# Two running sums for the routed tiles, and the output made from them at the end

### Which function is being tuned?

```python
x = x + ga * attention(layernorm(x) * (1 + ca) + sa)        # x is 8 x 1024 x 256; ga, gb: one row of 256 for each of 8 batches
h = layernorm(x) * (1 + cb) + sb
shared = silu(h @ w1.T) * (h @ w2.T) @ w3.T                  # hidden size 1024
scores = sigmoid(h @ router_w.T)
top_idx = top_k(scores + bias, 2)                            # 2 of 8 experts for each token
routed = sum over the 2 experts e: gate_e * (silu(h @ w12_e[:256].T) * (h @ w12_e[256:].T)) @ w3_e.T
x = x + gb * (shared + routed)                               # |gb| is at least 0.25
```

### What was edited?

There are now two arrays `sum0` and `sum1` in HBM; tile i adds into array i mod 2 and waits for tile i - 2. The base store goes into `sum0`, and `sum1` is zeroed in the first batch. A tile's output is scaled by the expert's gate alone, on VectorE from PSUM; the transposes of the one-hot columns, the matmuls that spread gb, and ScalarE's two scaled copies of a tile are gone. The base is x / gb (GpSimd scales x half a batch at a time by the reciprocal) plus the shared part, and the output is (sum0 + sum1) * gb, half a batch at a time: two loads, two VectorE passes, a store, 14 of them placed among the last tiles and two behind them. The tiles run in plain order, round 0 and then round 1. W_SCALE is folded into gb. The diff, cut to its core:

```diff
-ALONE = 7
-MIXED = TILES[1] - ALONE
-ORDER = [(0, i) for i in range(TILES[0] - MIXED)]
-ORDER += [x for i in range(MIXED) for x in ((0, TILES[0] - MIXED + i), (1, i))]
-ORDER += [(1, i) for i in range(MIXED, TILES[1])]
+ORDER = [(r, i) for r in range(2) for i in range(TILES[r])]
...
+FIRST += ((28, "zero", 0), (35, "zero", 1), (40, "zero", 2), (44, "zero", 3), (49, "zero", 4), (54, "zero", 5), (62, "zero", 6), (66, "zero", 7), (70, "zero", 8))
...
         def sums_of(engine, i):
 
-            engine.wait_ge(added[ORDER[i][0]], (ORDER[i][1] + 1) * ADDED)
+            engine.wait_ge(added[i % 2], (i // 2 + 1) * ADDED)
...
+        ZEROED = 16 * (B + 2)
+
+        OUT_FROM = TILES[0] + 1
+        OUT_EARLY = 2 * (B - 1)
...
+                    elif kind == "zero":
+                        sp.wait_ge(zeros_made, 1)
+                        if at[0] < B:
+                            sp.dma_start(sum_v[1][at[0]], zeros).then_inc(zeroed, 16)
+                        else:
+                            for p in range(2):
+                                sp.dma_start(spare_v[p], zeros[:, 0:RT, :]).then_inc(zeroed, 16)
...
-            def copy_out(b0, b1):
-                sp.dma_start(out[b0:b1].rearrange("b (p t) d -> p b (t d)", p=P),
-                             acc_dram[b0 * T:b1 * T, :].rearrange("(b p t) d -> p b (t d)", p=P, t=NT)).then_inc(out_done, 16)
-
-            last = ORDER.index((0, TILES[0] - 1))
+            def load_sums(m):
+                c = m % 4
+                if m >= 4:
+                    sp.wait_ge(out_sent[c], m // 4 * 16)
+                t = slice(4 * (m % 2), 4 * (m % 2) + 4)
+                for p, buf in enumerate((halves_a, halves_b)):
+                    sp.dma_start(buf[c], sum_v[p][m // 2][:, t, :]).then_inc(sums_in[c], 16)
+
+            def store_out(m):
+                sp.wait_ge(out_made, m + 1)
+                t = slice(4 * (m % 2), 4 * (m % 2) + 4)
+                sp.dma_start(out_v[m // 2][:, t, :], halves_a[m % 4]).then_inc(out_sent[m % 4], 16)
+
+            sp.wait_ge(up_full, at_up(B - 1, UPS - 1))
+            sp.wait_ge(gb_stored, 16)
+            sp.dma_start(gb_rows.rearrange("p t d -> p (t d)"), gb_dram.to_broadcast([P, B * D])).then_inc(gb_rows_in, 16)
             for i in range(END_STEPS + 4, ALL_TILES):
                 load_tile(i)
-                if i >= last + 3:
-                    if i == last + 3:
-                        sums_of(sp, last)
-                    copy_out(i - last - 3, i - last - 2)
-            for b in range(ALL_TILES - last - 3, B - 1):
-                copy_out(b, b + 1)
+                m = i - 4 - OUT_FROM
+                if m == 0:
+                    sums_of(sp, TILES[0] - 2)
+                    sums_of(sp, TILES[0] - 1)
+                    sp.wait_ge(part_done, 16 * (2 * B + 2))
+                if m >= 2:
+                    store_out(m - 2)
+                if m >= 0:
+                    load_sums(m)
+            for m in range(ALL_TILES - 4 - OUT_FROM, OUT_EARLY):
+                store_out(m - 2)
+                load_sums(m)
+            store_out(OUT_EARLY - 2)
+            store_out(OUT_EARLY - 1)
+            sums_of(sp, ALL_TILES - 2)
             sums_of(sp, ALL_TILES - 1)
-            copy_out(B - 1, B)
-            sp.wait_ge(out_done, 16 * B)
+            for m in range(OUT_EARLY, 2 * B):
+                load_sums(m)
+            for m in range(OUT_EARLY, 2 * B):
+                store_out(m)
+            for c in range(4):
+                sp.wait_ge(out_sent[c], 16 * (2 * B // 4))
 
...
             def add_tile(i):
 
-                r, n = ORDER[i]
-                pool.wait_ge(part_done, 16 * (2 * B + 2 * r))
+                pool.wait_ge(part_done, 16 * (2 * B + 2 * ORDER[i][0]))
+                pool.wait_ge(zeroed, ZEROED)
                 pool.wait_ge(y_ready, at_tile(i))
-                if n:
-                    pool.wait_ge(added[r], ADDED * n)
+                if i >= 2:
+                    sums_of(pool, i - 2)
                 for t in range(RT):
-                    gp.indirect_dma_start(acc_dram, bass.IndirectOffsetOnAxis(ap=tile_id[i % 4][:, t:t + 1], axis=0),
-                                          tile_out[i % 2][:, t, :], None, compute_op=ALU.add).then_inc(added[r], 16)
+                    gp.indirect_dma_start(sum_dram[i % 2], bass.IndirectOffsetOnAxis(ap=tile_id[i % 4][:, t:t + 1], axis=0),
+                                          tile_out[i % 2][:, t, :], None, compute_op=ALU.add).then_inc(added[i % 2], 16)
 
             def low(f, k):
-            def add_rest(f, k):
-
-                pool.wait_ge(out_scaled, at_down(f, k))
-                gp.tensor_tensor(norm[:, k % NT, :], norm[:, k % NT, :], x_sb[:, k % NT, :], ALU.add).then_inc(out_ready, 1)
+            def scale_x(f, h):
+
+                pool.wait_ge(norm2_ready, at_half(f, h))
+                apart(pool)
+                x = x_sb[:, 4 * h:4 * h + 4, :]
+                gp.tensor_tensor(x, x, gates[:, 1, :].unsqueeze(1).to_broadcast([P, 4, D]), ALU.mult).then_inc(x_scaled, 1)
 
...
                     elif kind == "hid":
                         low(f, at[0])
-                    elif kind == "down" and at[1] == PARTS_OF["down"] - 1:
-                        add_rest(f, at[0])
+                    elif kind == "ln":
+                        scale_x(f, at[0])
 
...
+            gp.memset(zeros, 0.0).then_inc(zeros_made, 1)
...
             def tile_hide(i):
                 if i >= 2:
                     act.wait_ge(y_full, at_tile(i - 2))
-                    act.wait_ge(y_ready, at_tile(i - 2))
                 act.wait_ge(tile_mixed, at_tile(i))
                 sc.activation(tile_hidden[i % 2][:, 0, :, :].rearrange("p h n -> p (h n)"), tile_silu[i % 2], ACT.Copy).then_inc(tile_high, 1)
-                act.wait_ge(gate_ready, at_tile(i))
-                act.wait_ge(scale_full, at_tile(i))
-                for t in range(RT):
-                    last = sc.activation(tile_scale[i % 2][:, t * D:(t + 1) * D], pv[:, t * D:(t + 1) * D], ACT.Copy, scale=tile_gate[i % 4][:, t:t + 1])
-                last.then_inc(scale_ready, 1)
 
...
             def take_down(f, v, k):
-                if k == 0:
-                    dve.wait_ge(gb_row_in, f * 16 + 16)
+                if k % 4 == 0:
+                    dve.wait_ge(x_scaled, at_half(f, k // 4))
                     apart(dve)
-                if k % 4 == 0:
 
                     dve.wait_ge(row_low, at_half(f, k // 4))
                     apart(dve)
                 dve.wait_ge(down_full, at_down(f, k + 1))
-                vec.tensor_tensor(norm[:, k % NT, :], buffer_of(v, ("down", k))[:, 0:D], gates[:, 1, :], ALU.mult).then_inc(out_scaled, 1)
+                vec.tensor_tensor(norm[:, k % NT, :], buffer_of(v, ("down", k))[:, 0:D], x_sb[:, k % NT, :], ALU.add).then_inc(out_ready, 1)
 
...
-                chain(vec.tensor_scalar(gb16[0:B, :], guard[:, 0, 1, :], GB_SCALE, None, ALU.mult), base)
-                chain(vec.scalar_tensor_tensor(gb_low, guard[:, 0, 1, :], GB_SCALE, gb16[0:B, :], ALU.mult, ALU.subtract), base)
-                chain(vec.tensor_scalar(guard[:, 0, 1, :], guard[:, 0, 1, :], 1.0 / W_SCALE, None, ALU.mult), base)
+                chain(vec.tensor_scalar(gb_sb, guard[:, 0, 1, :], 1.0 / W_SCALE, None, ALU.mult), base)
+                chain(vec.reciprocal(guard[:, 0, 1, :], gb_sb), base)
                 chain(vec.tensor_copy(guard[:, 1, 0, :], mod_rest[:, D:2 * D]), base)
...
             def out_tile(i, of):
                 if i >= 2:
                     sums_of(dve, i - 2)
-                dve.wait_ge(scale_ready, at_tile(i))
+                dve.wait_ge(gate_ready, at_tile(i))
                 dve.wait_ge(y_full, at_tile(i))
-                vec.tensor_tensor(tile_out[i % 2].rearrange("p t d -> p (t d)"), of[:, 0:RT * D], tile_scale[i % 2], ALU.mult).then_inc(y_ready, 1)
+                vec.tensor_tensor(tile_out[i % 2], of[:, 0:RT * D].rearrange("p (t d) -> p t d", t=RT),
+                                  tile_gate[i % 4].unsqueeze(2).to_broadcast([P, RT, D]), ALU.mult).then_inc(y_ready, 1)
+
+            def make_out(m):
+                c = m % 4
+                if m == 0:
+                    dve.wait_ge(gb_rows_in, 16)
+                dve.wait_ge(sums_in[c], (m // 4 + 1) * 32)
+                vec.tensor_tensor(halves_a[c], halves_a[c], halves_b[c], ALU.add).then_inc(sum_made, 1)
+                dve.wait_ge(sum_made, m + 1)
+                vec.tensor_tensor(halves_a[c], halves_a[c], gb_rows[:, m // 2, :].unsqueeze(1).to_broadcast([P, 4, D]), ALU.mult).then_inc(out_made, 1)
...
+                if 0 <= i - 1 - OUT_FROM < OUT_EARLY:
+                    make_out(i - 1 - OUT_FROM)
+            for m in range(ALL_TILES - 1 - OUT_FROM, 2 * B):
+                make_out(m)
...
                 last.then_inc(tile_full, 1)
-
-                if i >= 1:
-                    pe.wait_ge(scale_ready, at_tile(i - 1))
```

(102 more changed lines are left out.)

18 lines of the change are left out of this document (6 added, 12 removed).

### What did one profiled run look like?

The page is one execution under the profiler, slowest core; times in us unless marked ns, Lnnn a source line. Parts: engine busy times, 40 slices in busy tenths (PEclk is TensorE's granted clock), DMA queues, the critical chain, the costliest instruction groups (busy, mean ns, idle before and its releaser), DMA issues.

```text
span 2416.2 us, 52525 instructions
## 1 busy us (share of the span) xinstructions
PE 2132.4 (88%) x18306; PEld 1104.0 (46%) x18306; DVE 1601.5 (66%) x4422; ACT 1162.8 (48%) x1656; POOL 824.1 (34%) x906
## 2 busy tenths in 40 slices
PE   5788889998988998999889988999998999998985
PEld 2223334443434443344334343434345767676663
DVE  6797787778767866787678677776873654333432
ACT  0565554544444544444445444545554554545542
POOL 1111242333233331323232323232332666554543
PEclk7779999999999998999999999999999999999997
DMA  3244011111202010202020102010366554445574
GB/s 114 67 136 121 20 56 30 42 50 35 55 18 77 18 58 6 82 15 57 13 72 15 57 16 70 15 57 15 105 167 213 84 104 87 75 85 86 92 160 110
DMA packets 117052, 166.28 MB, mean 69 GB/s; under 512 B 14640, under 2 KB 94520, under 8 KB 116672
## 3 DMA queue, kind: packets, MB, share of 16 engines
q1 hardware_dynamic: 88192, 124.48, 18.1%
q0 software_dynamic: 28608, 38.36, 9.2%
HBM read 69.54 MB, written 75.94 MB: 60 GB/s over the span
## 4 chain that ended last, share of the span: by engine, by line
PE 51%; DVE 21%; issue 10%; DMA 6%; POOL 4%; ACT 4%; SPq 2%; another core or an unknown queue 1%; DVEq 0%; POOLq 0%; ACTq 0%
PE bank L1710 10%; DVE bank L1203 7%; PE bank L1762 6%; DVE max_part L1195 5%; PE bank L1736 5%; DMA acc<-arena,feat 5%; PE bank L1625 5%; PE misc L1696 4%; PE bank L1673 4%; PE bank L1649 3%; ACT arena L984 3%; PE bank L1753 2%; POOL acc L869 2%; PE pv L1696 2%; PE bank L1635 2%
## 5 line engine op out<-in xcount | busy, mean ns | idle before, releaser
L984 ACT ACTIVATE arena<-bank 128x1024 f32<-128x1024 f32 (+1 forms) x640 | 593.9, 935 | 530.2 <-PE bank L1673 503.5
L1203 DVE CUSTOM_DVE_ANT_0 bank<-bank,mask 128x512 f32<-128x512 f32 (+3 forms) x1024 | 473.2, 521 | 129.8 <-PE bank L1649 117.9
L1710 PE MATMUL bank<-feat_parts,ffn_sb 128*128 128x512 f16 x1536 | 388.7, 403 | 34.5 <-ACT arena L984 14.0
L800 POOL TENSOR_SCALAR_AFFINE_SELECT arena<-arena 128x512 f32<-128x512 f32 x256 | 168.5, 663 | 655.8 <-ACT arena L984 655.8
L1195 DVE TENSOR_REDUCE max_part<-bank 128x2 f32<-128x1024 f32 x256 | 312.6, 1221 | 37.4 <-PE bank L1649 35.7
L869 POOL DMA_INDIRECT acc<-arena,feat x156 | 244.3, 1566 | 259.8 <-DMA acc<-arena,feat 98.1
L1673 PE MATMUL bank<-arena 50*128 50x256 f16 (+1 forms) x2560 | 246.9, 273 | 71.5 <-DVE max_part L1195 22.0
L1649 PE MATMUL bank<-arena 48*128 48x512 f16 (+3 forms) x1536 | 235.4, 350 | 54.2 <-DVE max_part L1203 25.5
L1736 PE MATMUL bank<-parts,arena 128*128 128x256 f16 x1872 | 227.1, 279 | 32.1 <-DVE arena L1403 21.2
L1710 PEld LDWEIGHTS bank<-feat_parts,ffn_sb 128*128 128x128 f16 x1536 | 144.6, 102 | 239.6 <-issue 54.8
L1696 PE MATMUL misc<-arena,v_sb 128*32 128x256 f32 (+1 forms) x3072 | 243.1, 387 | 0.7 <-issue 0.7
(11 more groups left out here) (188 smaller groups left out, 2696.6 us busy)
## 6 DMA issues: line engine op xcount, KB each, us to landing
arena<-parts SPq DMA_DIRECT2D x384, 64.0 KB, 2.2
feat<-lists SPq DMA_DIRECT2D x78, 273.0 KB
lists<-rows SPq DMA_DIRECT2D x16, 682.5 KB
rows<-x SPq DMA_DIRECT2D x8, 1024.0 KB, 5.9
x_sb<-x SPq DMA_DIRECT2D x16, 512.0 KB
acc<-norm SPq DMA_DIRECT2D x16, 512.0 KB
ffn_parts<-hidden SPq DMA_DIRECT2D x8, 768.0 KB, 4.1
arena<-ffn_parts SPq DMA_DIRECT2D x8, 768.0 KB
```

The source lines that it names most:

```text
L800: gp.affine_select(p, p, [[0, GH], [1, P]], ALU.is_ge, 0.0, 0, -1).then_inc(masked, 1)
L984: sc.activation(to[:, :, lo:QC], of[:, :, lo:QC], ACT.Exp, scale=SCALE / QK_SCALE ** 2).then_inc(exp_done, 1)
L1203: last = vec.tensor_tensor_reduce(scored, scored, mask[:, 512 - nk:], scale=1.0, scalar=NEG, op0=ALU.add, op1=ALU.max, accum_out=max_part[ ...
L1710: last = mm(to[:, 512 * m:512 * m + 512], w_up[s][W_PART[i]][:, f, m * RH + h * P:m * RH + (h + 1) * P], feat_parts[:, A_PART[i], f, c * 5 ...
```

### What were the times without the change?

| what | value |
|---|---|
| time, median of 3 runs | 2409.95 us (2408.69 to 2416.88) |
| profiled execution: its own time, its span | 2417.94 us, 2416.2 us |
| mean granted TensorE clock | 0.944 |
| TensorE busy | 2132.4 us (88%) |
| VectorE busy | 1601.5 us (66%) |
| ScalarE busy | 1162.8 us (48%) |
| GpSimd busy | 824.1 us (34%) |
| first accumulating scatter issued, last one | 1871.7 us, 2406.4 us |

### Faster or slower?

New time over old: 0.9844, so faster.

| what | before | after |
|---|---|---|
| time, median | 2409.52 us (10 runs, 2398.40 to 2416.88) | 2368.57 us (9 runs, 2358.87 to 2383.91) |
| ratio | | 0.9844, 95% interval 0.9816 to 0.9871 |
| profiled execution: its own time, its span | 2417.94 us, 2416.2 us | 2366.8 us, 2365.1 us |
| TensorE busy, VectorE busy | 2132.4 us, 1601.5 us | 2056.9 us, 1646.5 us |

A forecast was written before the change was run, and what follows sets the result against it. The prediction took the accumulating scatter's chain of issue and landing, 6.3 us a tile, to bound the middle of the routed tiles. Its terms (-21, -8, -5, -20, +7, +2) gave together -45 us; it predicted 2363 us, between 2342 and 2384.

The forecast's parts named there:

- Main cause: Middle of the routed tiles: two sums share the landing latency, 16 tiles go from 6.3 to 5.0 us, -21 us.
- Work taken off TensorE: Beside the feed-forward: two 256-column and two short matmuls fewer, 0.34 us less for each of 25 steps, -8 us.
- The last tiles: Last 22 tiles, 145 us before: 9 at 5.0 us, 13 with the output's making at 6.2 us, 125 us, -20 us.
- The forecast's own way to a slower kernel: Last 13 tiles take 10 us each, and scaling x on GpSimd delays every batch's masks: 2,425 us; chance of slower 0.03.
- The end: After the last add: a load, two makings and a store instead of one copy, some 13 us instead of 6, +7 us.
- The loop over batches: In the loop: zeroing the second sum early and the new order of GpSimd's work cost +2 us.

### Why was the prediction right, and which of its terms were not?

The forecast was 2363 us, faster by 46 us (its terms add up to 45 us); measured were 2368.57 us against 2409.52 us, ratio 0.9844 (0.9816 to 0.9871), that is 38 us by the ratio and 41 us by the medians. Stretches of the tiles are told by the issue of each tile's add, tiles counted from 0.

- **Main cause, shown.** The forecast said that the one sum makes each tile wait until the add before it has landed, 6.3 us a tile, and that two sums let two adds share this latency. That holds. With nothing but a second array and the wait for tile i - 2 put into the kernel before, it took 2380.94 us, ratio 0.9869 (0.9844 to 0.9894), some 32 us less (this kernel leaves out joining the arrays, so its output lacks what the odd tiles add). With nothing but the wait for tile i - 1 put back into the changed kernel, it took 2470.34 us, ratio 1.022 (1.0203 to 1.0237). In the changed kernel's trace 14 tiles (40 to 54) that were set by landings take 72.3 us where they took 91.1 us: 18.8 us less, and 21 us were forecast for the 16 tiles there. With the wait for tile i - 1 they take 91.8 us again, with the second array alone 74.5 us.
- **Work taken off TensorE: right in kind, mis-sized.** The forecast put two 16-row matmuls and two transposes of 16 columns, which the change takes out of each tile, at 0.34 us a tile, by the pace of full matmuls, -8 us over the 25 tiles that share TensorE with the feed-forward. Put back alone, they made a tile's step there 7.91 us instead of 6.96 us, and the kernel took 2402.48 us, 25 us more by the ratios. Tiles 14 to 40 took 201.4 us before and 184.4 us after: 17 us less, twice the term; with the small matmuls back they took 202.5 us. In this kernel the pace of full matmuls doesn't price the small ones: the four cost 0.95 us a tile.
- **The last tiles: the step that failed.** The forecast gave the 13 tiles that carry the output's making 6.2 us each and the nine before them 5.0 us each, and so 20 us less for the last 22 tiles. From tile 54 to 64 the time is about the same (52.2 and 53.4 us), and the last 13 took 7.0 us each (90.4 us, where before they took 95.8 us): 4 us less from tile 54 on, not 20. What it lacked is the length of a transfer beside many others: it went by 1 MB that landed in 5.9 us, but in this stretch the DMA share is 0.99, and in its chain a load of half a batch of one sum, 0.5 MB, takes 9.60 us and an add 6.48 us to land. VectorE stands 18.7 us waiting for these loads. Leaving out half of the early loads (of the second sum) cut this wait to 3.0 us, took the stretch to 75.1 us and the kernel to 2356.24 us, ratio 0.9794 (0.9744 to 0.9843); cutting VectorE's passes to an eighth of their columns left the kernel at 2370.75 us. So the transfers were the main cost; that the passes cost nothing is not shown, since the stretch fell to 82.0 us with them cut, but it took 83.9 us with the passes whole and the small matmuls back. The forecast's own way to a slower kernel, 10 us for each of these tiles because adds and output slow each other, is what came with the wait for tile i - 1 put back: 11 us each. The Trainium skill's page "DMA: Bandwidth & Descriptors" (section "Issuing engines are not separate DMA queues") says that transfers issued by different engines run on the same 16 DMA engines and interleave. The trace agrees: GpSimd's adds, which landed in about 3.8 us at tile 40, took 4.5 to 12.9 us beside SyncE's loads and stores of the output in the kernel that waited for tile i - 1.
- **The end.** Forecast +7 us, measured +13.5 us (11.7 us from the last add's issue before, 25.2 us after). The chain of the changed kernel's end (start us, us, what):

```profile
2339.86 1.54 POOL sum L892
2341.40 5.46 issue
2346.86 0.22 POOLq L359
2347.08 3.73 DMA sum<-arena,feat
...
2352.25 7.17 DMA o_tok<-sum
2359.42 0.02 issue
2359.44 1.24 DVE feat L1444
```

  The last tile's add has landed 10.9 us after its first transfer's issue (2339.86 to 2350.81), where before it took some 5.6 us. The landing is not what grew: the second transfer lands in 3.73 us. GpSimd issues it 5.46 us late, and the trace shows nothing that it waits for; before, the pause between the two was 0.30 us. With half of the early loads left out it was 3.08 us, with the second array alone 0.78 us, and with the wait for tile i - 1, where no other add is under way, 0.30 us; its cause stays open. So some 5 us of the 6.5 us that the forecast missed here are this pause; from the landing to the end it had 13 us, and 14.3 us were measured, with 7.17 us for the load of both sums.
- **The loop over batches.** +2 us were forecast for zeroing and for GpSimd's new order. In the pair of traces the loop is 19.9 us shorter, but most of that goes with TensorE's clock. The same stretch of five batches (from the 161st to the 561st exponential) in five traces, first two with the loop of before (the kernel before, and it with the second sum alone), then three with the loop of after (the change whole, the same with the small matmuls put back, and with the wait for i - 1 put back); each row gives the stretch, its length, the busy time of PE, PEld, DVE, ACT and POOL, TensorE's mean granted clock, DMA share and GB/s:

```profile
458.60:1632.40 1173.80, 1057.48 (x9098) 478.79 (x9090) 860.52 (x2430) 559.95 (x732) 355.39 (x436) 0.95 0.14 40
```

```profile
459.40:1626.90 1167.50, 1046.04 (x9098) 476.39 (x9090) 859.46 (x2430) 560.02 (x732) 355.36 (x436) 0.96 0.14 41
```

```profile
463.00:1616.90 1153.90, 1041.50 (x9098) 475.59 (x9090) 855.86 (x2430) 559.71 (x732) 346.67 (x396) 0.97 0.14 41
```

```profile
467.10:1631.40 1164.30, 1044.07 (x9098) 475.91 (x9090) 855.50 (x2430) 559.82 (x732) 346.75 (x396) 0.96 0.14 40
```

```profile
472.70:1641.60 1168.90, 1046.60 (x9098) 476.52 (x9090) 856.05 (x2430) 559.46 (x732) 345.90 (x396) 0.96 0.14 40
```

  The loop of after takes 1153.9 to 1168.9 us, longer where the mean granted clock is lower: within it TensorE is mostly at 2.4 GHz, with stretches at 1.2 GHz that differ from run to run (75, 86 and 90 us in all in these three). Two more traces with it, half of the early loads left out and the passes narrowed, take 1155.8 and 1155.2 us at 0.97. Where the traces have a clock of 0.96, the loops are 1167.5 us (before) and 1164.3 to 1168.9 us (after). So the surplus of the profiled pair (51 us apart, where the medians are 41 us apart) goes with the clock; that the clock is its cause is argued and was not tested by itself. Whether the change shortens the loop by a few us stays open. Behind the loop, from the 561st exponential to the first add, the two traces of the loop of before take 239.3 us each and the five of the loop of after 233.9 to 235.7 us; ahead of it, the 161st exponential comes at 459 us in the two and at 462 to 473 us in the five.

The forecast total was good partly by luck. From the first add's issue to the end the pair of traces shows 30 us less (544.5 and 514.1 us), where the forecast's terms for this part add up to 47 us: TensorE's relief was undersized by some 9 us, the last tiles oversized by 16 us, the end missed by 6 us, and the rest gave some 3 us less than forecast. The other 8 to 11 us of the measured gain must lie ahead of the first add, where a loss of 2 us was forecast, and the traces, which differ there by up to 24 us among themselves, do not settle why.

The second sum alone gave 32 us and the removed small matmuls about 25 us by the ratios, together 57 us; the change whole gave 38 us. So about 19 us were paid for the rest of the change, above all for making the output from two arrays. The two kernels that stand apart by just this rest, the second sum alone and the change with the small matmuls put back, were timed side by side at 2380.94 and 2402.48 us, 21.5 us apart; in their traces 18.5 us of it lie behind the issue of tile 64's add.

### What carries over to other kernels?

Where a chain of waits alternates between the issue and the landing of one kind of transfer, a second destination lets two transfers share the latency, and the next limit sets what that is worth (here 6.5 us a tile fell to TensorE's 5.2 us). The price comes where the two destinations are joined: count the bytes in flight in that stretch, and take latencies from a stretch where as many transfers are under way, not from a quiet one (here 9.60 us against 5.9 us). A few small matmuls between large ones are priced by the starts in a timeline, not by their columns (here 0.95 us a tile, not 0.34 us).

### What did the runs show of the hardware?

- Two matmuls of 16 rows by 256 columns between full ones pushed the next full one back by 0.42 us in the kernel before (starts of the last up matmul, 2283.87 us as worked out from its group's rows, and of the first down matmul, 2284.40 us, 0.53 us apart, where full ones follow each other in 0.11 us). Full matmuls of the same columns would have added 0.22 us. The Trainium skill's page "TensorEngine Tiling (Array Packing)" (section "Key Properties") says that changing the tiling mode drains TensorE; the gap fits that, but no run here shows in which mode the small ones ran.
- An accumulating scatter of 128 rows of 1 KB landed in about 3.8 us in a stretch with a DMA share of 0.50, and in 4.5 to 12.9 us, mostly over 6.5 us, in one with a share of 0.71 beside the output's loads and stores (both with the wait for tile i - 1).
- At a DMA share of 0.96 to 1.03 the transfer engines moved 252 to 313 GB/s among the last 13 tiles of four kernels, so a full share was no fixed rate.
- The same loop, with the same instructions, took 1153.9 to 1168.9 us in five traces, along with a mean granted clock of 0.97 to 0.96.
